# B_gate and B_up loaded per adapter and spread on chip, A_down gathered later, the splits of W_down on DVE

### What is the reference?

```python
def lora_add(base, inp, A, B):                       # layer_idx = 0
    Ab = A[layer_idx][lora_indices]                  # (32, 16, in): one adapter per batch
    Bb = B[layer_idx][lora_indices]                  # (32, out, 16)
    t = jnp.einsum('bri,bni->bnr', Ab, inp)
    return base + jnp.einsum('bor,bnr->bno', Bb, t) * SCALE
gate = lora_add(jnp.einsum('bnh,fh->bnf', x, W_gate), x, A_gate, B_gate)
up = lora_add(jnp.einsum('bnh,fh->bnf', x, W_up), x, A_up, B_up)
act = jax.nn.silu(gate) * up
down = lora_add(jnp.einsum('bnf,hf->bnh', act, W_down), act, A_down, B_down)
x = x + down
...
x = x + attention(x)        # q and k norms, rope, paged cache, softmax, Wo
```

### Which lines change?

B_gate and B_up of all 16 adapters are loaded once into `rest`, on the sync engine's queue behind chunk 0 of W; W's chunk 1 follows. GpSimd copies the columns of 16 batches to their places, DVE and ScalarE those of 8 each, between their LoRA operations, with the adapters' numbers in registers. All four gathers of A_down are issued behind the staging of chunk 0, and its turns come one chunk later, with one more at the end (chunk 0 turns the identity in its place). The row numbers for the gathers are made with an iota on chip in place of a loaded constant, and DVE waits for `own` only at its first use. In `ffn_down` DVE splits both halves of act, GpSimd keeps the sums of x, and the rope arithmetic starts one step earlier. The core of the diff:

```diff
+
+        def own_b(batch, number):
+            return (b_of(batch).rearrange("p g x -> p (g x)"),
+                    rest[:, bass.ds(number, 1), :, :].rearrange("p a g x -> p (a g x)"))
...
-                with nc.allow_non_contiguous_dma("the numbers of the adapters"):
-                    sp.dma_start(keep["adapters"][:, :], io["adapter"].rearrange("(o b) -> o b", o=1)).then_inc(adapters_full, 16)
...
-                for c in range(2):
+                load_w(0)
+                for g, b in enumerate((io["B_gate"], io["B_up"])):
+                    sp.dma_start(rest[0:PAD0, :, g, :], b[0, :, 0:FC * PAD0, :].rearrange("a (p j) r -> p a (j r)", j=FC))\
+                        .then_inc(rest_full, 16)
+                sp.wait_ge(rest_zero, 1)
+                for g, b in enumerate((io["B_gate"], io["B_up"])):
+                    for first, end in ((PAD0, PAD0 + 16), (PAD0 + 16, FP)):
+                        sp.dma_start(rest[first:end, :, g, :], b[0, :, FC * first:FC * end, :]
+                                     .rearrange("a (p j) r -> p a (j r)", j=FC)).then_inc(rest_full, 16)
+                    with nc.allow_non_contiguous_dma("the last row of every adapter"):
+                        sp.dma_start(rest[FP:FP + 1, :, g, 0:RANK], b[0, :, W_ROWS_TAIL:F, :].rearrange("a f r -> f a r"))\
+                            .then_inc(rest_full, 16)
+                for c in range(1, FC):
                     load_w(c)
                 sp.wait_ge(adapters_full, 16)
-                for n in range(NG):
-                    numbers = adapter_numbers(sp, keep, n, mybir.EngineType.SP)
-                    for j in range(GB):
-                        for g, b in enumerate((io["B_gate"], io["B_up"])):
-                            sp.dma_start(b_of(GB * n + j)[0:PAD0, g, :],
-                                         b[0, bass.ds(numbers[j], 1), 0:FC * PAD0, :]
-                                         .rearrange("a (p j) r -> (a p) (j r)", j=FC)).then_inc(b_full, 16)
-                for c in range(2, FC):
-                    load_w(c)
...
+                nc.gpsimd.iota(rank[:, :], pattern=[[0, NG]], base=0, channel_multiplier=1).then_inc(rank_ready, 1)
+                pool.wait_ge(rank_ready, 1)
...
-                for n in (2, 3):
-                    load_ad(n)
                 pool.wait_ge(adapters_full, 16)
-                pool.wait_ge(rest_full, 16 * 6)
-                for g in range(2):
-                    pool.wait_ge(a_full[g], 16 * NG)
-                pool.wait_ge(ad_zero, 2)
-                pool.wait_ge(ad_full, 16 * 2)
-                for n in range(NG):
+                pool.wait_ge(rest_full, 16 * 8)
+                for n in (0, 1):
                     numbers = adapter_numbers(pool, keep, n, mybir.EngineType.Pool)
                     for j in range(GB):
-                        nc.gpsimd.tensor_copy(b_of(GB * n + j)[PAD0:P, :, :].rearrange("p g x -> p (g x)"),
-                                              rest[PAD0:P, bass.ds(numbers[j], 1), :, :].rearrange("p a g x -> p (a g x)"))\
-                            .then_inc(rest_gathered, 1)
-                pool.wait_ge(rest_gathered, B)
-                pool.wait_ge(st_full, NX + NA)
-                for n in (0, 1):
-                    load_ad(n)
-                pool.wait_ge(b_full, B_LOADS)
+                        dst, src = own_b(GB * n + j, numbers[j])
+                        nc.gpsimd.tensor_copy(dst, src).then_inc(b_gathered, 1)
+                pool.wait_ge(b_gathered, B)
...
                 for c in range(FC):
                     stage(c, BG)
                     stage(c, BU)
+                    if c == 0:
+                        pool.wait_ge(st_full, NX + NA)
+                        for n in range(NG):
+                            load_ad(n)
...
-                    a.dma_start(rank[:, :], io["rank_of"]).then_inc(ids_full, 16)
+                    a.dma_start(keep["adapters"][:, :], io["adapter"].rearrange("(o b) -> o b", o=1)).then_inc(adapters_full, 16)
                     a.dma_start(own[:, :], io["own"]).then_inc(own_full, 16)
-                a.wait_ge(rest_zero, 1)
-                for g, b in enumerate((io["B_gate"], io["B_up"])):
-                    for first, end in ((PAD0, PAD0 + 16), (PAD0 + 16, FP)):
-                        a.dma_start(rest[first:end, :, g, :], b[0, :, FC * first:FC * end, :]
-                                    .rearrange("a (p j) r -> p a (j r)", j=FC)).then_inc(rest_full, 16)
-                    with nc.allow_non_contiguous_dma("the last row of every adapter"):
-                        a.dma_start(rest[FP:FP + 1, :, g, 0:RANK], b[0, :, W_ROWS_TAIL:F, :].rearrange("a f r -> f a r"))\
-                            .then_inc(rest_full, 16)
...
+                a.wait_ge(adapters_full, 16)
+                numbers = adapter_numbers(a, keep, 3, mybir.EngineType.Activation)
                 for n in range(NL):
                     a.wait_ge(lx_done, n + 1)
                     nc.scalar.activation(lh[:, n // 2, half(n % 2)], lx[:, n % 2, :], ACT.Copy).then_inc(lh_done, 1)
+                    a.wait_ge(rest_full, 16 * 8)
+                    for j in (2 * n, 2 * n + 1):
+                        dst, src = own_b(3 * GB + j, numbers[j])
+                        nc.scalar.activation(dst, src, ACT.Copy).then_inc(b_gathered, 1)
...
-                dve.wait_ge(ids_full, 16 * (NG + 1))
-                nc.vector.tensor_scalar(rows[:, :], ids[:, :], float(RANK), rank[:, 0:1], ALU.mult, ALU.add)\
-                    .then_inc(rows_done, 1)
-                dve.wait_ge(own_full, 16)
+                dve.wait_ge(rank_ready, 1)
+                nc.vector.tensor_scalar(rank[:, :], rank[:, :], RANK - 1, None, ALU.bitwise_and).then_inc(rank_done, 1)
+                dve.wait_ge(rank_done, 1)
+                dve.wait_ge(ids_full, 16 * NG)
+                nc.vector.scalar_tensor_tensor(out=rows[:, :], in0=ids[:, :], scalar=float(RANK), in1=rank[:, :],
+                                               op0=ALU.mult, op1=ALU.add).then_inc(rows_done, 1)
...
-                    n = ITEMS * c + AD
+                    n = ITEMS * c + (AD if c < FC else 0)
...
+                    if n == 0:
+                        dve.wait_ge(own_full, 16)
...
+                dve.wait_ge(adapters_full, 16)
+                numbers = adapter_numbers(dve, keep, 2, mybir.EngineType.DVE)
+
+                def gather_b(j):
+                    dst, src = own_b(2 * GB + j, numbers[j])
+                    nc.vector.tensor_copy(dst, src).then_inc(b_gathered, 1)
+
                 for n in range(1, NL):
                     mask_lora(n)
                     lora_lo(n - 1)
+                    dve.wait_ge(rest_full, 16 * 8)
+                    for j in (2 * n - 2, 2 * n - 1):
+                        gather_b(j)
                 lora_lo(NL - 1)
+                for j in (GB - 2, GB - 1):
+                    gather_b(j)
...
+                        if c == FC - 1 and h == 1:
+                            copy_ad(FC)
...
-                    if n == AD:
+                    if n == ITEMS + AD:
...
-                            src = adn[k].rearrange("p (f j) -> p j f", j=FC)[:, c, :]
+                            src = adn[k].rearrange("p (f j) -> p j f", j=FC)[:, c - 1, :] if c else ident[:, :]
...
+                def turn_last_ad():
+                    n = ITEMS * FC
+                    ge(pe, tp_done, n - 1)
+                    for k in range(4):
+                        last = nc.tensor.transpose(tp[:, n % 2, k * P:(k + 1) * P],
+                                                   adn[k].rearrange("p (f j) -> p j f", j=FC)[:, FC - 1, :], ident[:, :])
                     last.then_inc(tp_full, 1)
...
-                        mm = nc.tensor.matmul(ptd[:, n, 0:GT], adT[:, c % 2, n, :], act[:, c, of_group(n)],
+                        mm = nc.tensor.matmul(ptd[:, n, 0:GT], adT[:, (c + 1) % 2, n, :], act[:, c, of_group(n)],
...
+                    else:
+                        turn_last_ad()
                     group(c, 1, 1)
+                pe.wait_ge(tp_done, ITEMS * FC + 1)
...
-                def lo_of_act(s):
-                    pool.wait_ge(act_hi, 2 * s + 1)
-                    nc.gpsimd.tensor_tensor(acl[:, s % NS, 1, :], act[:, s % FC, half(1)],
-                                            ach[:, s % NS, 1, :].bitcast(F32), ALU.subtract).then_inc(act_lo1, 1)
...
-                for s in range(2):
-                    lo_of_act(s)
...
-                for s in range(2, NSTEP):
-                    lo_of_act(s)
-                    if s in (5, 6, 7, 8):
-                        old_x(s - 5)
-                    if s in (16, 17, 18, 19):
-                        old_x(s - 12)
+                for n in range(NY):
+                    old_x(n)
...
                 def lo_of(s):
-                    dve.wait_ge(act_hi, 2 * s + 2)
-                    nc.vector.tensor_tensor(acl[:, s % NS, 0, :], act[:, s % FC, half(0)],
```

(66 more changed lines are left out.)

### What did one profiled run look like?

One profiled execution on the slowest core, in us unless ns is written; L12 is line 12 of the kernel. 1 busy time (PEld: TensorE's weight loads), 2 busy tenths in 40 slices (PEclk: granted clock), 3 DMA queues, 4 the chain that ended last, 5 costly groups with the idle time before them and its releaser, 6 DMA issues. The chain is left out here.

```text
span 1546.8 us, 27763 instructions
## 1 busy us (share of the span) xinstructions
PE 1471.8 (95%) x8976; PEld 1297.8 (84%) x8976; DVE 925.9 (60%) x2380; ACT 749.0 (48%) x1915; POOL 530.6 (34%) x926
## 2 busy tenths in 40 slices
PE   3599999988999999998999999999999999999999
PEld 3488887766888888886999999999999999978887
DVE  2222222684666666753878888888888888733333
ACT  2121211542444446852666666666666666633332
POOL 4500000651333333313555555555555555100000
PEclk7799999998999999998999999999999999999999
DMA  8500103003665665575555555555555556583431
GB/s 218 134 27 31 37 14 101 32 28 110 187 187 169 189 189 176 173 246 203 177 191 192 191 192 191 191 192 191 192 188 193 189 186 207 187 282 113 136 109 55
DMA packets 170554, 239.57 MB, mean 155 GB/s; under 512 B 19293, under 2 KB 112637, under 8 KB 169278
## 3 DMA queue, kind: packets, MB, share of 16 engines
q1 hardware_dynamic: 148900, 165.31, 34.0%
q0 software_dynamic: 19648, 72.03, 13.8%
q10 hardware_dynamic: 1882, 0.67, 0.3%
HBM read 179.24 MB, written 58.72 MB: 154 GB/s over the span
## 5 line engine op out<-in xcount | busy, mean ns | idle before, releaser
L1469 ACT ACTIVATE pr<-pr,nmax 128x544 f32<-128x544 f32 x256 | 191.7, 749 | 210.3 <-DVE nmax L1526 210.3
L1576 PE MATMUL pS<-kg,qb 128*128 128x288 f32 (+1 forms) x1024 | 281.8, 398 | 7.5 <-PEq L924 4.6
L1599 PEld LDWEIGHTS pO<-pT,vg 128*128 128x128 f32 x2048 | 268.6, 192 | 13.3 <-ACT pT L1478 0.3
L1599 PE MATMUL pO<-pT,vg 128*128 128x128 f32 x2048 | 269.9, 275 | 0.2 <-ACT oo L1486 0.2
L1526 DVE CUSTOM_DVE_ANT_0 pr<-pS,mask,rstd_b 128x544 f32<-128x544 f32 x256 | 200.6, 784 | 75.0 <-PE pS L1576 71.1
L1295 POOL COPY kg<-kc 128x256 f32 x512 | 189.4, 421 | 120.6 <-PE pS L1576 86.9
L1576 PEld LDWEIGHTS pS<-kg,qb 128*128 128x128 f32 x1024 | 176.5, 193 | 37.9 <-issue 5.6
L1205 POOL TENSOR_TENSOR rr<-kg 128x512 f32<-128x512 f32 x80 | 103.3, 1292 | 198.6 <-DVE kg L1161 198.6
L1585 PE MATMUL pP<-ident,pr 128*128 128x128 f32 x1024 | 160.8, 280 | 0.0
L1277 PE MATMUL pp<-wTh_q,xh 128*128 (+1 forms) x384 | 158.2, 412 | 1.4 <-DVE wTl_q L1103 1.4
L1279 PE MATMUL pp<-wTh_q,xl 128*128 (+1 forms) x384 | 150.9, 393 | 0.0
(11 more groups left out here) (200 smaller groups left out, 2787.4 us busy)
## 6 DMA issues: line engine op xcount, KB each, us to landing
q_s<-qvo SPq DMA_DIRECT2D x64, 256.0 KB, 2.3
qb<-q_s SPq DMA_DIRECT2D x64, 256.0 KB, 4.3
o_s<-oo SPq DMA_DIRECT2D x32, 512.0 KB, 5.3
vn<-v_s SPq DMA_DIRECT2D x192, 64.0 KB, 2.8
on<-in_L_cond_Wo_dram SPq DMA_DIRECT2D x16, 512.0 KB, 4.7
wo_s<-wo SPq DMA_DIRECT2D x16, 512.0 KB, 3.6
kn<-in_L_cond_k_cache_dram SPq DMA_DIRECT2D x16, 512.0 KB, 4.5
v_s<-qvo SPq DMA_DIRECT2D x16, 512.0 KB, 3.1
```

The source lines that it names most:

```text
L1469: nc.scalar.activation(pr[:, k % 4, 0:NKEY], pr[:, k % 4, 0:NKEY], ACT.Exp, bias=nmax[:, i:i + 1], scale=-1.0, accum_out=total[:, i:i + 1] ...
L1576: mm = nc.tensor.matmul(pS_keys[:, keys], qb[h // HH][:, h % HH, :], kg[m % 2][:, first_page:end_page, h, :], start=True, stop=True)
L1599: nc.tensor.matmul(out, vg[m % 2][:, c, HD * h:HD * (h + 1)], pT[:, i, P * c:P * (c + 1)], start=(c == 0), stop=False)
```

### How fast was the old version?

| | |
|---|---|
| median of 3 runs | 1551.06 us (1549.23 to 1551.36) |
| the profiled execution, its span | 1548.58 us, 1546.8 us |
| busy: TensorE, DVE, ScalarE, GpSimd | 95%, 60%, 48%, 34% |
| 0 to 20 us: TensorE busy, granted clock, DMA | 5.62 us, 0.88, 173 GB/s |
| 20 to 40 us | 10.10 us, 0.60, 262 GB/s |
| 40 to 60 us | 9.92 us, 0.82, 139 GB/s |
| 60 to 80 us | 11.64 us, 0.66, 107 GB/s |
| 80 to 100 us | 20.00 us, 1.00, 27 GB/s |
| 340 to 360, 360 to 380 us: TensorE busy, granted clock | 15.73 us, 0.91 and 14.72 us, 0.74 |

### Faster or slower?

Faster: a run takes 1.3% less time than it did.

The kernel takes 1529.8 us (1528.33 to 1530.89, 3 runs) against 1551.06 us: ratio 0.9869, 95% interval 0.985 to 0.9889. The spans of the two profiled executions, 1526.6 and 1546.8 us, differ by 20.2 us.

A forecast was written before the change was run, and what follows sets the result against it. TensorE was taken as bound by what feeds it: B's staging in the first stage and DVE's splits in W_down. Gains of 22 + 5 - 1 = 26 us gave 1525 us, range 1515 to 1538.

The forecast's parts named there:

- The first stage's gain: First stage: TensorE can turn B at about 46 us and not at 67.7, a gain of 22 us.
- 7.5 MB are there at 35 us: Ahead of the first staging: x, W chunk 0, A_gate, A_up and B, 7.5 MB, land by about 35 us at 173, then 262 GB/s.
- the copies take 9 us: First stage: GpSimd's sixteen copies of B, priced at 0.55 us each, take 9 us; DVE and ScalarE share the rest.
- the LoRA products should not be later: First stage: LoRA products, which ended near 49 us, are over by B's turn at about 46 us, as two waits shrink.
- The step on W_down: W_down: DVE takes GpSimd's half of the splits, two alone costing about what one did; 5 us of 9.3 us waits return.
- The 1 us for one more turn of A_down: End of the first stage: the extra turn of A_down costs about 1 us.
- The slower case: W_down: DVE's splits stay at 1.3 us without GpSimd, 22 add 28 us; with B late too, 1556 us; slower 0.03.

### Why was the prediction right in its size, and where its sum was off?

The main cause: the copies of B start at 39.8 us, where B was all there only at 66.9 before, so TensorE starts the eleven chunks of W 14.7 us sooner (its first turn, or transpose, of B at 53.05 and not 67.71 us). A second trace of the same first stage has that turn at 54.91 us, 12.8 us sooner. W_down is the second cause, 6.4 us shorter in the two traces and 4.8 in the mean of all. The forecast was 1525 us in 1515 to 1538, from gains of 22 and 5 us less 1 us; measured were 1529.8 us, 21.3 us less than before. The first stage's gain was the term that was too large, by 7 us: the turn was forecast at 46 us, and of the 7 us some 5 are B's landing and 2 the way from there. The range was wide enough to hold that.

- **B's landing is the cause, and it has no single part.** With the bytes and the number of transfers of the kernel before and most of what ran ahead put back, at fixed addresses, the first turn of B was at 68.1 us and the kernel took 1547.2 us. Alone, the bytes of before put B 10.5 us later and the number of loads 6.7; the two together put it only 8.4 us later (1535.7 us). What ran ahead adds 10.1 us to that: about 3.7 are two gathers of A_down (3.6 us in the changed kernel, 3.8 in the kernel before); chunk 1 of W and a first load that goes out 6.4 us later (12.33 and 5.96 us) are in the other 6, not separated. Of the last 8.6 us, up to 66.9, some 3 are by estimate the other two gathers of A_down: in the kernel before they went out just ahead of B's last eight loads, which took medians of 5.2 and 5.4 us to land and not 2.0. The rest (the addresses from registers, the tail loads on another queue) stays open.

- **The step "7.5 MB are there at 35 us" was mis-sized: 39.8 us.** The bytes were right; the rate was not. DMA moved 214 GB/s to 20 us and not 173, but from 20 to 40 us 182 and not 262, and from 32.5 to 40 us its share was about 0.4. A chunk of W loads 125 rows, and while one runs by itself the trace shows a third of the engines at work (changed kernel: stretch, us; busy and instructions of TensorE, its weight loads, DVE, ScalarE, GpSimd; granted clock, DMA share, GB/s):

```profile
67.00:69.00 2.00, 2.00 (x17) 1.82 (x16) 0.00 (x0) 0.50 (x2) 0.04 (x1) 1.00 0.31 120
69.00:71.00 2.00, 2.00 (x12) 1.70 (x11) 1.29 (x2) 0.58 (x2) 0.70 (x2) 1.00 0.30 116
```

  With W's chunk 0 put behind B, the copies began at 36.04 us. That chunk is 0.5 MB, and 0.5 MB less ahead of B is worth 2.7 us at 182 GB/s by itself (an estimate), so how much of the 3.8 us is due to its few engines is not shown. By the Trainium skill, "DMA: Bandwidth & Descriptors", section "Why a DMA increments its semaphore by 16 and not by 1", a transfer uses the largest number of engines up to 16 that divides the size of the slowest dimension on both of its sides, which for 125 rows is 5; the share of 0.31 is 5/16, so the trace agrees.

- **The step "the copies take 9 us" left out what stands between them.** From the start of GpSimd's copies to B's first turn it was 13.2 us. GpSimd's copies were done after 7.5 us; the last two on DVE, put behind its LoRA operations, ended at 52.19, and GpSimd stood 4.9 us for them. Where B came later, in the kernels with more or smaller loads, the same way took 9.7 us. With B 3.8 us sooner the way took 14.2 us, 6.55 of them GpSimd's stand for DVE, and the time relative to the kernel before stayed the same (0.9866 and 0.9869).

- **The step "the LoRA products should not be later" failed.** They were to be over by the turn of B at 46 us, and end where they did: the turn of W behind them starts at 49.09 us, before at 48.88. The two waits that were to shrink did (row numbers at 14.7 and not 18.1 us, 3.3 and not 7.6 us for x's split), but A's gathers then took a median of 7.6 us to land and not 5.4, beside B's loads. With B's loads held until A was there, the gathers took 3.6 us and W's turn came at 42.17 us, but B's turn at 54.64: the kernel took 1532.5 us.

- **The step on W_down was right in its mechanism, and its size was met in part by luck.** DVE took over GpSimd's 22 splits and was busy 65.95 us, before 67.92: its splits of act were busy 35.9 us and not 28.7, and the rest, the table arithmetic above all, more than paid that back. With W_down alone put back to the old form the kernel took 1537.1 us, and W_down 92.3 us again. The forecast counted waits only, 5 us of 9.3; the wait for DVE's splits fell by 3.0 us, to 6.3. The other 3.3 us of the two traces are shorter matmuls at a granted clock of 0.98 and not 0.94, a term that the forecast did not have and that is not shown to be the change's: the new W_down behind another first stage (two gathers of A_down ahead of the copies) has 0.94, stands of 8.0 us and 88.0 us in all. The Trainium skill, "SBUF — State Buffer", section "Who interferes with whom", says that a DVE instruction with two inputs in SBUF contends with a GpSimd instruction that reads SBUF; the trace agrees: 0.69 us for a split alone, 1.65 us beside GpSimd.

- **The 1 us for one more turn of A_down cannot be seen.** From B's first turn to the stage's last product it is 200.5 us in both kernels. Other traces of the new form of that stretch have 201.0 to 202.0 us, and another of the old form 201.5, so a term of 1 us is below what they resolve.

The slower case, DVE's splits staying at 1.3 us without GpSimd, did not come: two take 1.29 us together. The splits still stretch where GpSimd works at the same time, 3.46 us for two.

### What carries over to other kernels?

When a load is shortened, ask what stood in parallel with it and will now stand behind it: here the copies of B started 27.1 us ahead of the old first staging, and 12.4 us of that went to the copies themselves and to what stood between them, where the old kernel had its loads put most of B in place. Price the first microseconds by all transfers together, in their order and by the engines that each can use, and not by the bytes of the one that is waited for. A wait's length says little when both of its ends move: with B cut into 64 loads TensorE waited 13.8 us for it and not 2.9, and the turn was only 3.1 us later. And before two traces are compared, see how far two traces of the same code differ: here the same first stage ended 2.8 us apart.

### What did the runs show of the hardware?

- With 64 loads of 66 KB the copies of B started 2.2 us sooner than with the same bytes in four loads of about 1 MB and the tails (48.23 and 50.38 us), and the gathers beside them landed sooner too (A_up's first turn at 31.23 and 35.62 us), in one trace of each.
- In the kernel before, a 66 KB load took a median of 2.0 us to land, and 5.2 us where two gathers of A_down had gone out just ahead of it.
- A load's issue can hold the sync engine for microseconds. In the changed kernel the second large load of B did so (start, us):

```profile
6.92 8.52 SPq L182 DMA_DIRECT2D kc<-in_L_cond_B_up_dram  x1
```

- The same 357 matmuls of W_down took 78.0 us at a granted clock of 0.98 over the stage and 81.3 us at 0.94. Fewer stands of TensorE did not decide which: with stands of 8.0 us one trace of the new W_down has 0.94, and with 8.1 another has 0.98.
